# Two attention blocks of an eight-core megakernel: other PSUM banks for the last transposed scores, and another order of ScalarE, TensorE and GpSimd around them

## The chip, the cores and the metric

One Trainium2 chip, 8 cores, one launch. Each core computes one of the 8 batch elements from start to end; the cores share nothing but the weights in memory. The metric is the device time of the slowest core, in microseconds (us).

## What is computed

The reference is a chain of six layers on an activation of 8 x 128 channels x 16 x 16. Per core that is a matrix of 128 channels by 256 tokens:

```python
x = _L0_conv_ref(x, ...)                        # one-head attention over 256 tokens
x = x + _L1_conv_ref(_gn(x), ...)               # 8 heads of 16, full attention
t = _to_tokens(x)
t = t + _L2_attn_ref(_ln_t(t))                  # one-head attention, no weights
t = t + _L2_ffn_ref(_ln_t(t), ...)              # 8 experts x 512, exact gelu, top 2 gates
t = t + _L3_attn_ref(_ln_t(t), ...)             # 8 heads of 16, rope, window of 32 keys
t = t + _L3_ffn_ref(_ln_t(t), ...)              # top 2 of 8 experts x 64, and a shared one
```

The change touches the two blocks with 8 heads, called L1 (full attention) and L3 (windowed) below, and the splitting of the weights `W1` of the expert layer, which is done beside L1.

## The kernel before

Each engine has its own program, written out by hand, and semaphores join the five. Nothing is scheduled by a tool: the order of calls in the text is the order on the engine, and an engine that waits holds up all that stands behind it.

**One attention block** (`attention`, in one version per engine) works on 8 heads u = 0 to 7 over all 256 tokens. PSUM has 8 banks of 128 x 512.

- TensorE `scores(u)` (L433 in L1; L426, L428, L429 with the window's mask in L3) puts the scores, queries by keys, into a ring of three banks, 0 to 2. VectorE takes the largest score of each query from the bank (L969, tile `negmax`, semaphore `s_nm`); only then may the bank be written again.
- The largest scores go through in three groups of heads, (0, 1, 2), (3, 4, 5) and (6, 7). After a group VectorE splits the numbers into a rounded part and a rest (L974, L975, tile `shift_T`, semaphore `s_sp`). TensorE `turn_shift(g)` transposes them into bank 3 (L470). ScalarE `keep_shift(g)` copies them to SBUF (L803, tile `shift`) for the first two groups, VectorE (L979) for the third.
- TensorE `scoresT(u)` (L452; L448 is the mask in L3) computes the same scores once more, keys by queries, in a second ring of three banks, 4 to 6: head u goes to bank 4 + u % 3, so that from u = 3 on it waits for the exponential of head u - 3 (`s_E`). `shifts(u)` (L460) subtracts the largest scores on top of them by a small product. It needs its group's `shift`.
- ScalarE takes the exponential of that bank (L808, tile `ET`) and gives the bank back.
- TensorE `values(half)` (L487) multiplies four heads at a time with the values, into banks 7 and 2: the first half needs exponentials 0 to 3, the second all eight. VectorE copies the first result (L984), ScalarE the second (L818), and transposes, division, projection, residual and the next layer norm follow one after the other (L495 to L1012).

`drive` (L359) issues products of zeros whose result nobody reads; they stand where TensorE would otherwise be idle.

**The split of W1.** The expert layer multiplies by `W1` in two parts, 8 chunks of 128 x 512: ScalarE rounds a chunk (`round_W1`, L769, tile `W1_hi`) and VectorE subtracts for the rest (`rest_of_W1`, L945, tile `W1_lo`, semaphore `s_w1l`). ScalarE rounds chunks 0 to 3 ahead of the exponentials of L1, chunk 4 in the middle of them, after head 2 (L811), and chunks 5 to 7 after the block. VectorE takes chunks 0 to 2 in L1 behind the third `shift`, chunks 3 and 4 at the end of the block, 5 to 7 after the layer norm. The first product that reads them is that of the expert layer (L622), which waits for the chunk that it reads.

**GpSimd** prepares constants, then the rope weights (`cosw`, `sinw`, L319 to L324, needed in L3), is idle until the expert layer, where it adds the two halves of `h_s` (L335) and VectorE does the same for seven of the 32 tiles (L1075), and in L3 it subtracts for the rest of the last experts' weights (`ex_lo`, L352).

Of the kernel before, what the change touches and what calls it, by code (L numbers as in the profile page):

```python
# [21 lines left out]
ACT = mybir.ActivationFunctionType  # L22
# [20 lines left out]
QK_BANKS, V_BANK, V3_BANK = (1, 2), 6, 7  # L43
XC_BANKS, R2_BANKS = (0, 3), (5, 4)
S_RING, T_RING = 3, 3


RSQRT_BITS, RSQRT_SCALE = 521616403.0, 0.82407290
# [30 lines left out]
def build(nc, A, out):  # L79
    with ExitStack() as ctx:  # L80
# [6 lines left out]
        bank = [ctx.enter_context(nc.psum_tensor(f"bank{k}", [P, 512], F32)) for k in range(8)]  # L87
# [38 lines left out]
        FPC = 4  # L126
        W1_CHUNKS = FT // FPC
# [122 lines left out]
        with nc.Block() as block:  # L250
# [17 lines left out]
            def _(pool):  # L268
# [46 lines left out]

                H = HD // 2
                wide, half = [P, NT, 2, HD], [P, NT, 2, H]
                pool.wait_ge(s_l3w, 16)
                nc.gpsimd.tensor_tensor(cosw[:, :, :, :], rope[:, 0, :, None, :].broadcast_to(wide),  # L319
                                        norm_w[:, None, :, :].broadcast_to(wide), ALU.mult).then_inc(s_rope, 1)  # L320
# [34 lines left out]
            def _(pe):  # L355
                def drive(place, b):

                    for _ in range(DRIVE[place]):
                        nc.tensor.matmul(bank[b][:, 0:N], drive_in[:, 0:P], drive_in[:, :], start=True, stop=True)  # L359
# [57 lines left out]
                def attention(L, windowed, W, residual):  # L417
# [23 lines left out]

                    def scoresT(u):

                        if u >= T_RING:
                            pe.wait_ge(s_E[L], u - T_RING + 1)
                        to = bank[S_RING + 1 + u % T_RING]
                        if windowed:
                            nc.tensor.matmul(to[:, 0:2 * KEYS], identb[:, :], bandTb[:, :, :].rearrange("p t s -> p (t s)"),  # L448
                                             start=True, stop=False, skip_group_check=True)
                        for kt in range(NT):  # L450
                            cols, queries = spans(kt)
                            nc.tensor.matmul(to[:, cols], Kp[:, u, T(kt)], Qs[:, u // HPB, queries],  # L452
                                             start=(not windowed and kt == 0), stop=False, skip_group_check=True)

                    def shifts(u, g, n):
                        to = bank[S_RING + 1 + u % T_RING]
                        i = MAX_GROUPS[g].index(u)
                        for kt in range(NT):
                            cols, queries = spans(kt)
                            ins = nc.tensor.matmul(to[:, cols], picks[n][:, i, :], shift[g][:, queries],  # L460
                                                   start=False, stop=(kt == NT - 1), skip_group_check=True)
                        ins.then_inc(s_T[L], 1)
# [70 lines left out]
                    scores(5)  # L533
                    turn_shift(0)
                    drive(f"l{L}_after_turn0", 7)
                    shifted((0, 1, 2))
                    scores(6)
                    scores(7)
                    turn_shift(1)
                    drive(f"l{L}_after_turn1", 7)  # L540
                    scoresT(3)
                    scoresT(4)
                    shifted((3, 4))
                    turn_shift(2)
                    scoresT(5)
                    shifted((5,))
                    scoresT(6)
                    shifted((6,))
                    scoresT(7)
                    shifted((7,))  # L550
                    values(0, bank[7])
                    values(1, bank[2])
# [60 lines left out]
                def up(f, x):  # L613

                    pair, half = f // 2, f % 2
                    to = bank[U_BANKS[pair % len(U_BANKS)]][:, half * N:(half + 1) * N]
                    if x == "hi":
                        if half == 0 and pair >= len(U_BANKS):
                            pe.wait_ge(s_z, pair - len(U_BANKS) + 2)
                        pe.wait_ge(s_w1l, f // FPC + 1)  # L620
                        for i, w in enumerate((W1_hi, W1_lo)):
                            nc.tensor.matmul(to, w[:, f, :], XN_C[1][:, :], start=(half == 0 and i == 0), stop=False, skip_group_check=True)  # L622
                    else:
                        nc.tensor.matmul(to, W1_hi[:, f, :], XN_lo[1][:, :], start=False, stop=(half == 1),  # L624
                                         skip_group_check=True).then_inc(s_U, 1)
# [117 lines left out]
            def _(act):  # L743
# [27 lines left out]
                def attention(L, windowed, meanwhile):  # L771
# [33 lines left out]
                    def exponentials(us):  # L805
                        for u in us:
                            act.wait_ge(s_T[L], u + 1)
                            nc.scalar.activation(ET[:, u, 0:width], bank[S_RING + 1 + u % T_RING][:, 0:width], ACT.Exp,  # L808
                                                 scale=HD ** -0.5).then_inc(s_E[L], 1)
                            if L == 1 and u == 2:  # L810
                                round_W1(4)  # L811

                    keep_shift(0)
                    exponentials((0, 1, 2))
                    keep_shift(1)
                    exponentials((3, 4, 5, 6, 7))
                    act.wait_ge(s_PV[L], 2)
                    nc.scalar.copy(o_raw[:, 1, :], bank[2][:, 0:N]).then_inc(s_ov1[L], 1)  # L818
                    act.wait_ge(s_oT[L], 1)
# [80 lines left out]
            def _(dve):  # L900
# [47 lines left out]
                def attention(L, windowed):  # L948
# [30 lines left out]
                    nc.vector.tensor_copy(shift[last][0:2 * len(MAX_GROUPS[last]), :], bank[S_RING][0:2 * len(MAX_GROUPS[last]), 0:N]).then_inc(s_sh[L], 1)  # L979

                    if L == 1:
                        rest_of_W1(range(0, 3))
                    dve.wait_ge(s_PV[L], 1)
                    nc.vector.tensor_copy(o_raw[:, 0, :], bank[7][:, 0:N]).then_inc(s_ov0[L], 1)  # L984
                    for half, b in enumerate((3, 6)):
# [228 lines left out]
```

## Time and profile before

| what | us |
|---|---|
| median of 3 runs | 117.1 |
| lowest and highest run | 116.53, 117.36 |
| the profiled execution's own time | 117.15 |
| span in its profile, slowest core (core 1) | 115.4 |
| spans of the 8 cores | 114.0 to 115.4 |
| granted TensorE clock, every core | 1.00 of full speed |
| busy time of TensorE, VectorE, ScalarE, GpSimd on core 1 | 101.2, 83.9, 59.6, 33.5 |

The span runs from the first to the last instruction of a core; the execution's own time has 1.75 us more around it (start and end of the program). All times of rows are counted from the span's start. L1 fills the stretch from about 17 to 36 us, L3 that from about 82 to 100 us, and the expert layer lies between them, from about 44 to 74 us.

### The profile page before, as it was taken

The page shows a single profiled execution, that of the slowest core. Times are in us where ns is not written, and L with a number is a line of the kernel's source. Part 1 is how long each engine was busy: PE and PEld are TensorE (multiplying, and loading weights), DVE is VectorE, ACT ScalarE, POOL GpSimd, SP SyncE. Part 2 cuts the span into 40 slices and gives each one's busy share as a digit, 9 for nine tenths or more (in the row PEclk, how much of TensorE's full clock was granted, in tenths as well). Part 3 has the DMA queues.
Part 4 walks back from the last instruction along what each step waited for, and adds up shares of the span by engine and source line. Part 5 has one row for each costly group of instructions (what it writes and reads, how often), then busy time and mean ns, then how long its engine had stood idle before and what let it go on. Part 6 is the DMA issues. An engine that isn't in the chain of part 4 may idle for free.

```text
span 115.4 us, 2074 instructions; the slowest of 8 cores (114.0 to 115.4 us)
## 1 busy us (share of the span) xinstructions
PE 101.2 (88%) x731; PEld 83.6 (72%) x731; DVE 83.9 (73%) x231; ACT 59.6 (52%) x133; POOL 33.5 (29%) x72
## 2 busy tenths in 40 slices
PE   6997998698999899789989978999379799899990
PEld 4675778577867568779979957998269598678860
DVE  5734566797768978799999999169897852475761
ACT  5042007948816333579997888264376365213800
POOL 7700578000000000049997774034005400000000
PEclk9999999999999999999999999999999999999999
DMA  3698999800000000000000000000000000000001
GB/s 74 133 263 256 329 312 329 322 35 0 0 6 0 0 0 0 0 3 0 9 0 0 0 0 0 0 6 0 3 0 0 0 6 0 0 0 6 0 0 45
DMA packets 1420, 6.16 MB, mean 53 GB/s; under 512 B 305, under 2 KB 770, under 8 KB 1154
## 3 DMA queue, kind: packets, MB, share of 16 engines
q1 hardware_dynamic: 1266, 5.90, 16.8%
q10 hardware_dynamic: 144, 0.13, 0.4%
q8 instruction: 6, 0.10, 0.4%
q14 instruction: 4, 0.03, 0.1%
HBM read 5.90 MB, written 0.13 MB: 52 GB/s over the span
## 4 chain that ended last, share of the span: by engine, by line
PE 50%; DVE 34%; ACT 7%; issue 6%; POOL 1%; DVEq 0%; ACTq 0%
PE bank L629 8%; DVE z_s L1087 6%; PE bank L359 4%; PE bank L460 3%; DVE negmax L969 3%; PE bank L487 3%; PE bank L694 3%; DVE Kp L964 3%; PE bank L622 2%; PE bank L736 2%; DVE stats L997 2%; DVE Qs L961 1%; PE bank L452 1%; ACT ET L808 1%; PE bank L376 1%
## 5 line engine op out<-in xcount | busy, mean ns | idle before, releaser
L335 POOL TENSOR_TENSOR h_s<-ET 128x256 f32<-128x256 f32 x25 | 17.6, 739 | 33.4 <-ACT ET L862 32.9
L359 PE MATMUL bank<-drive_in 128*128 128x256 bf16 x171 | 24.1, 283 | 1.1 <-DVE drive_in L902 1.1
L862 ACT ACTIVATE ET<-z_s,l2w 128x512 f32<-128x512 f32 x32 | 20.3, 710 | 3.5 <-DVE z_s L1087 3.5
L359 PEld LDWEIGHTS bank<-drive_in 128*128 128x128 bf16 x171 | 17.0, 102 | 3.9 <-DVE drive_in L902 1.1
L629 PE MATMUL bank<-h_s,W 128*128 128x256 f32 x64 | 17.6, 385 | 1.8 <-DVE h_s L1075 1.4
L1087 DVE TENSOR_TENSOR z_s<-bank,PB 128x1024 f32<-128x1024 f32 (+1 forms) x17 | 18.6, 1150 | 0.0
L629 PEld LDWEIGHTS bank<-h_s,W 128*128 128x128 f32 x64 | 10.5, 188 | 3.6 <-DVE h_s L1075 2.5
L622 PE MATMUL bank<-XN_C,W_hi 128*128 128x256 f32 x32 | 12.6, 395 | 0.0
L969 DVE TENSOR_REDUCE negmax<-bank 128x2 f32<-128x512 f32 (+1 forms) x16 | 8.5, 584 | 1.9 <-PE bank L429 1.2
L624 PE MATMUL bank<-XN_lo,W_hi 128*128 128x256 f32 x32 | 8.9, 283 | 0.0
L622 PE MATMUL bank<-XN_C,W_lo 128*128 128x256 f32 x32 | 8.9, 279 | 0.0
L808 ACT ACTIVATE ET<-bank 128x512 f32<-128x512 f32 (+1 forms) x16 | 7.3, 518 | 2.7 <-PE bank L460 2.4
L622 PEld LDWEIGHTS bank<-XN_C,W_lo 128*128 128x128 f32 x32 | 6.1, 189 | 0.5
L622 PEld LDWEIGHTS bank<-XN_C,W_hi 128*128 128x128 f32 x32 | 6.0, 189 | 0.5
L460 PE MATMUL bank<-shift,pick_of 128*128 128x256 f32 (+2 forms) x32 | 5.6, 288 | 0.6 <-ACT shift L803 0.5
L452 PE MATMUL bank<-Qs,Kp 128*128 128x256 f32 (+2 forms) x32 | 6.1, 298 | 0.0
L624 PEld LDWEIGHTS bank<-XN_lo,W_hi 128*128 128x128 f32 x32 | 5.9, 188 | 0.0
L1075 DVE TENSOR_TENSOR h_s<-ET 128x256 f32<-128x256 f32 x7 | 5.8, 824 | 0.2 <-ACT ET L862 0.2
L512 PE MATMUL bank<-ident,qk_T 128*128 128x128 f32 x32 | 4.0, 275 | 2.1 <-DVE qk_T L956 2.1
L460 PEld LDWEIGHTS bank<-shift,pick_of 128*128 128x128 f32 x32 | 4.4, 189 | 1.4 <-ACT shift L803 1.4
L512 PEld LDWEIGHTS bank<-ident,qk_T 128*128 128x128 f32 x32 | 3.4, 140 | 2.6 <-issue 2.0
L352 POOL TENSOR_TENSOR ex_lo<-exw,ex_hi 128x512 fp32r<-128x512 f32 (+1 forms) x3 | 2.9, 1011 | 8.2 <-ACT ex_hi L881 8.2
(261 smaller groups left out, 205.9 us busy)
## 6 DMA issues: line engine op xcount, KB each, us to landing
W<-in_W SPq DMA_DIRECT2D x2, 2048.0 KB, 16.0
exw<-in_exw SPq DMA_DIRECT2D x1, 836.0 KB, 19.1
l3w<-in_l3w SPq DMA_DIRECT2D x1, 304.0 KB, 4.6
l1w<-in_l1w SPq DMA_DIRECT2D x1, 256.5 KB, 5.6
xs<-in_x ACTq DMA_DIRECT2D x1, 128.0 KB, 2.3
out<-XN_T SPq DMA_DIRECT2D x1, 128.0 KB, 1.7
wd<-in_wd SPq DMA_DIRECT2D x1, 64.5 KB, 2.1
Sdown<-in_Sdown SPq DMA_DIRECT2D x1, 32.0 KB, 19.9
```

Of the source, the lines that this page charges most:

```text
L335: nc.gpsimd.tensor_tensor(h_s[:, f % H_RING, :], g_s[:, f % G_RING, 0, :], g_s[:, f % G_RING, 1, :], ALU.add).then_inc(s_hp, 1)
L359: nc.tensor.matmul(bank[b][:, 0:N], drive_in[:, 0:P], drive_in[:, :], start=True, stop=True)
L452: nc.tensor.matmul(to[:, cols], Kp[:, u, T(kt)], Qs[:, u // HPB, queries], start=(not windowed and kt == 0), stop=False, skip_group_check= ...
L460: ins = nc.tensor.matmul(to[:, cols], picks[n][:, i, :], shift[g][:, queries], start=False, stop=(kt == NT - 1), skip_group_check=True)
L512: ins = nc.tensor.transpose(bank[3 + 2 * t + g][:, T(2 * kind + b)], qk_T[:, t, kind, first:first + HPB, :, :].rearrange("p h r d -> p (h ...
L622: nc.tensor.matmul(to, w[:, f, :], XN_C[1][:, :], start=(half == 0 and i == 0), stop=False, skip_group_check=True)
L624: nc.tensor.matmul(to, W1_hi[:, f, :], XN_lo[1][:, :], start=False, stop=(half == 1), skip_group_check=True).then_inc(s_U, 1)
L629: nc.tensor.matmul(bank[7][:, 0:N], W2[:, f, :], h_s[:, f % H_RING, :], start=(f == 0), stop=(f == FT - 1)).then_inc(s_D, 1)
L808: nc.scalar.activation(ET[:, u, 0:width], bank[S_RING + 1 + u % T_RING][:, 0:width], ACT.Exp, scale=HD ** -0.5).then_inc(s_E[L], 1)
L862: nc.scalar.activation(g_s[:, f % G_RING, :, :], z_s[:, f // 2 % Z_RING, f % 2, :, :], ACT.Gelu, bias=b1[:, f:f + 1]).then_inc(s_g, 1)
L969: nc.vector.tensor_reduce(negmax[:, :, u], bank[u % S_RING][:, 0:width].rearrange("p (t k) -> p t k", t=NT), AX.X, ALU.max, negate=True).t ...
L1087: nc.vector.tensor_tensor(z_s[:, pair % Z_RING, tiles, :, :], up[:, tiles, :, :].broadcast_to(shape), PB[:, None, :, :].broadcast_to(shape ...
```

## The change

Five edits, the first three in both blocks or in L1, the last two in the split of W1.

1. The transposed scores of heads 6 and 7 go to banks 0 and 1, those of the score ring, and wait for the largest scores of heads 6 and 7 instead of the exponentials of heads 3 and 4 (L1 and L3).
2. TensorE's order (L1 and L3): `scores(6)` stands in front of the first group's shifts, `scoresT(5)` in front of `turn_shift(2)`, `scoresT(7)` in front of the shifts of head 6.
3. ScalarE's order in L1 alone: the second `keep_shift` stands behind two exponentials instead of three.
4. ScalarE rounds chunk 4 of W1 behind all exponentials of L1, not after the third.
5. GpSimd subtracts for chunks 0 and 1 of W1, each behind one group's split of VectorE in L1 and all ahead of the rope weights; VectorE keeps chunk 2 there. The expert layer's first product waits for all 8 chunks.

```diff
+SPARE_T = (6, 7)
+T_BANKS = (4, 5, 6, 4, 5, 6, 0, 1)
...
+                for c in range(2):
+                    pool.wait_ge(s_sp[1], c + 1)
+                    pool.wait_ge(s_w1h, c + 1)
+                    nc.gpsimd.tensor_tensor(W1_lo[:, FPC * c:FPC * (c + 1), :], W1[:, FPC * c:FPC * (c + 1), :],
+                                            W1_hi[:, FPC * c:FPC * (c + 1), :], ALU.subtract).then_inc(s_w1l, 1)
                 pool.wait_ge(s_l3w, 16)
...
                     def scoresT(u):
 
-                        if u >= T_RING:
+                        if u in SPARE_T:
+                            pe.wait_ge(s_nm[L], u + 1)
+                        elif u >= T_RING:
                             pe.wait_ge(s_E[L], u - T_RING + 1)
-                        to = bank[S_RING + 1 + u % T_RING]
+                        to = bank[T_BANKS[u]]
...
+                    scores(6)
                     shifted((0, 1, 2))
-                    scores(6)
                     scores(7)
...
+                    scoresT(5)
                     turn_shift(2)
-                    scoresT(5)
                     shifted((5,))
                     scoresT(6)
+                    scoresT(7)
                     shifted((6,))
-                    scoresT(7)
                     shifted((7,))
...
-                        pe.wait_ge(s_w1l, f // FPC + 1)
+                        pe.wait_ge(s_w1l, W1_CHUNKS)
...
-                            if L == 1 and u == 2:
-                                round_W1(4)
 
                     keep_shift(0)
-                    exponentials((0, 1, 2))
+                    exponentials((0, 1) if L == 1 else (0, 1, 2))
                     keep_shift(1)
-                    exponentials((3, 4, 5, 6, 7))
+                    exponentials((2, 3, 4, 5, 6, 7) if L == 1 else (3, 4, 5, 6, 7))
+                    if L == 1:
+                        round_W1(4)
...
                     if L == 1:
-                        rest_of_W1(range(0, 3))
+                        rest_of_W1(range(2, 3))
```

`shifts` and the exponentials read the same table of banks. Line numbers of the changed kernel are 2 to 9 higher.

ScalarE in L1, from the first kept shift to the copy of the second result (`shift0` and `shift1` are the kept shifts of the first two groups, `ET` the exponentials, `W1_hi` a rounded chunk). Before:

```order
L803 CAST shift0<-bank3 6x256
L808 ACTIVATE ET<-bank4 128x512
L808 ACTIVATE ET<-bank5 128x512
L808 ACTIVATE ET<-bank6 128x512
L769 CAST W1_hi<-W1 128x512
L803 CAST shift1<-bank3 6x256
L808 ACTIVATE ET<-bank4 128x512
L808 ACTIVATE ET<-bank5 128x512
L808 ACTIVATE ET<-bank6 128x512
L808 ACTIVATE ET<-bank4 128x512
L808 ACTIVATE ET<-bank5 128x512
```

ScalarE at the same place with the change:

```order
L812 CAST shift0<-bank3 6x256
L817 ACTIVATE ET<-bank4 128x512
L817 ACTIVATE ET<-bank5 128x512
L812 CAST shift1<-bank3 6x256
L817 ACTIVATE ET<-bank6 128x512
L817 ACTIVATE ET<-bank4 128x512
L817 ACTIVATE ET<-bank5 128x512
L817 ACTIVATE ET<-bank6 128x512
L817 ACTIVATE ET<-bank0 128x512
L817 ACTIVATE ET<-bank1 128x512
L778 CAST W1_hi<-W1 128x512
```

One exponential and one rounding no longer stand ahead of `shift1`; the last two exponentials read banks 0 and 1, and the rounding comes after them.

TensorE in L1, from the transposed shifts of the third group to the first values; L452 is `scoresT`, L460 the shifts with the number of their group, L487 the values. Before:

```order
L470 MATMUL bank3<-ident,shift_T2 4x128 [waits l1_shift_kept,l1_shift_split]
L470 MATMUL bank3<-ident,shift_T2 4x128
L452 MATMUL bank6<-Qs,Kp 128x256 [waits l1_exp]
L452 MATMUL bank6<-Qs,Kp 128x256
L460 MATMUL bank6<-shift1,pick_of_3 128x256 [waits l1_shift_kept]
L460 MATMUL bank6<-shift1,pick_of_3 128x256
L452 MATMUL bank4<-Qs,Kp 128x256 [waits l1_exp]
L452 MATMUL bank4<-Qs,Kp 128x256
L460 MATMUL bank4<-shift2,pick_of_2 128x256 [waits l1_shift_kept]
L460 MATMUL bank4<-shift2,pick_of_2 128x256
L452 MATMUL bank5<-Qs,Kp 128x256 [waits l1_exp]
```

TensorE at the same place with the change (L461, L479 and L469 are the same three functions):

```order
L461 MATMUL bank6<-Qs,Kp 128x256 [waits l1_exp]
L461 MATMUL bank6<-Qs,Kp 128x256
L479 MATMUL bank3<-ident,shift_T2 4x128 [waits l1_shift_kept,l1_shift_split]
L479 MATMUL bank3<-ident,shift_T2 4x128
L469 MATMUL bank6<-shift1,pick_of_3 128x256 [waits l1_shift_kept]
L469 MATMUL bank6<-shift1,pick_of_3 128x256
L461 MATMUL bank0<-Qs,Kp 128x256 [waits l1_negmax]
L461 MATMUL bank0<-Qs,Kp 128x256
L461 MATMUL bank1<-Qs,Kp 128x256 [waits l1_negmax]
L461 MATMUL bank1<-Qs,Kp 128x256
L469 MATMUL bank0<-shift2,pick_of_2 128x256 [waits l1_shift_kept]
L469 MATMUL bank0<-shift2,pick_of_2 128x256
```

Head 5's `scoresT` moved ahead of the transposes; those of heads 6 and 7 stand together and wait for `l1_negmax` instead of `l1_exp`. The number of products between the first of these rows and the values is the same.

## Rows read from the trace of the kernel before

**Rows 1.** The chain of waits, 24 to 36 us: start us, us, what.

```profile
25.96 1.58 ACT ET L808 x3
...
27.54 0.50 ACT W_hi L769
```

**Rows 2.** The timeline of ScalarE in L1: start us, us, what, idle before.

```profile
25.01 0.36 ACT L803 CAST shift<-bank 6x256 fp32r<-6x256 f32 x1 [1.06 <-PE bank L470]
...
27.92 0.36 ACT L803 CAST shift<-bank 6x256 fp32r<-6x256 f32 x1
...
28.87 2.56 ACT L808 ACTIVATE ET<-bank 128x512 f32<-128x512 f32 x5 [0.59 <-PE bank L460]
```

**Rows 3.** The timeline of TensorE in L1.

```profile
24.59 0.38 PE L470 MATMUL bank<-ident,shift_T 128*6 128x128 f32 x2
...
26.79 0.38 PE L470 MATMUL bank<-ident,shift_T 128*6 128x128 f32 x2
...
27.15 0.72 PE L452 MATMUL bank<-Qs,Kp 128*128 128x256 f32 x4
...
28.33 0.74 PE L460 MATMUL bank<-shift,pick_of 128*128 128x256 f32 x4 [0.46 <-ACT shift L803]
...
30.69 1.93 PE L487 MATMUL bank<-ET,vall 128*32 128x256 f32 x32
```

**Rows 4.** The timeline of VectorE in L1.

```profile
24.45 1.88 DVE L969 TENSOR_REDUCE negmax<-bank 128x2 f32<-128x512 f32 x3
...
26.57 0.17 DVE L975 TENSOR_TENSOR shift_T<-negmax,shift_T 128x6 f32<-128x6 f32 x1
...
28.00 0.17 DVE L974 CAST shift_T<-negmax 128x4 fp32r<-128x4 f32 x1
...
28.20 0.17 DVE L975 TENSOR_TENSOR shift_T<-negmax,shift_T 128x4 f32<-128x4 f32 x1
```

**Rows 5.** The tile W_lo: duration ns min/median/max, first and last start us, forms.

```profile
L622 PEld LDWEIGHTS bank<-XN_C,W_lo x32: 187/189/193, 44.3 to 65.8; 128*128 128x128 f32 x32
...
L945 DVE TENSOR_TENSOR W_lo<-W,W_hi x8: 668/683/687, 29.7 to 40.7; 128x512 fp32r<-128x512 f32 x8
```

**Rows 6.** GpSimd by groups (busy us, mean ns), then its timeline around 19 us.

```profile
L352 POOL TENSOR_TENSOR ex_lo<-exw,ex_hi 128x512 fp32r<-128x512 f32 x2 | 2.5, 1277 | 8.2 <-ACT ex_hi L881 8.2
...
18.94 0.32 POOL L319 TENSOR_TENSOR cosw<-l3w 128x64 f32<-128x64 f32 x1
...
19.82 0.25 POOL L324 TENSOR_TENSOR sinw<-l3w 128x32 f32<-128x32 f32 x1
```

**Rows 7.** The timelines of GpSimd and VectorE in L3, 87 to 91 us.

```profile
87.90 2.94 POOL L352 TENSOR_TENSOR ex_lo<-exw,ex_hi 128x512 fp32r<-128x512 f32 x3 [8.23 <-ACT ex_hi L881]
...
88.58 0.63 DVE L974 CAST shift_T<-negmax 128x6 fp32r<-128x6 f32 x1
...
89.24 1.18 DVE L975 TENSOR_TENSOR shift_T<-negmax,shift_T 128x6 f32<-128x6 f32 x1
```

**Rows 8.** The timelines of TensorE and ScalarE in L3, 90 to 94 us.

```profile
90.70 0.49 PE L359 MATMUL bank<-drive_in 128*128 128x256 bf16 x3
...
91.31 0.88 PE L460 MATMUL bank<-shift,pick_of 128*128 128x160 f32 x6
...
92.04 0.31 PE L426 MATMUL bank<-bandb,identb 128*128 128x320 bf16 x1
...
92.38 0.31 PE L426 MATMUL bank<-bandb,identb 128*128 128x320 bf16 x1
...
92.72 0.38 PE L470 MATMUL bank<-ident,shift_T 128*6 128x128 f32 x2
...
93.13 0.36 ACT L803 CAST shift<-bank 6x256 fp32r<-6x256 f32 x1 [0.25 <-PE bank L470]
```

**Rows 9.** The timeline of VectorE in the expert layer, core 1, then core 2.

```profile
58.86 1.68 DVE L1075 TENSOR_TENSOR h_s<-ET 128x256 f32<-128x256 f32 x1
...
58.58 0.98 DVE L1075 TENSOR_TENSOR h_s<-ET 128x256 f32<-128x256 f32 x1
```

More of the change, by code:

```diff
@@ L455, in shifts @@
                     def shifts(u, g, n):
-                        to = bank[S_RING + 1 + u % T_RING]
+                        to = bank[T_BANKS[u]]
                         i = MAX_GROUPS[g].index(u)
@@ L807, in exponentials @@
                             act.wait_ge(s_T[L], u + 1)
-                            nc.scalar.activation(ET[:, u, 0:width], bank[S_RING + 1 + u % T_RING][:, 0:width], ACT.Exp,
+                            nc.scalar.activation(ET[:, u, 0:width], bank[T_BANKS[u]][:, 0:width], ACT.Exp,
                                                  scale=HD ** -0.5).then_inc(s_E[L], 1)
-                            if L == 1 and u == 2:
-                                round_W1(4)
                     keep_shift(0)
-                    exponentials((0, 1, 2))
+                    exponentials((0, 1) if L == 1 else (0, 1, 2))
                     keep_shift(1)
-                    exponentials((3, 4, 5, 6, 7))
+                    exponentials((2, 3, 4, 5, 6, 7) if L == 1 else (3, 4, 5, 6, 7))
+                    if L == 1:
+                        round_W1(4)
                     act.wait_ge(s_PV[L], 2)
```

## The prediction

> **What bounds the kernel now.** I read the chain of waits first, then the timelines of the engines where the chain passes L1 and L3. In L1 the chain goes through ScalarE: three exponentials from 25.96 to 27.54, and right behind them 0.50 us of rounding a chunk of W1 [rows 1]. Only then comes the second kept shift, at 27.92 [rows 2], though its transposes were done long before: they began at 26.79 [rows 3], and the first kept shift started 0.42 us after its own transposes (24.59, then 25.01) [rows 2, 3]. So the second shift could have been copied at 27.21, and it is 0.71 us late because of its place in ScalarE's order. TensorE sits idle for it: its shifts of heads 3 and 4 start at 28.33, 0.41 us after the copy starts [rows 2, 3]. From there TensorE has no gap until the values at 30.69 [rows 3]. Everything behind the values (transposes, division, projection, layer norm) hangs on them one after another, so what is won there is won for the end of the kernel.
>
> **L1, the second shift.** With the change it stands behind two exponentials. One lasts a third of 1.58 us, 0.53 [rows 1]; the first starts at 25.96, and as `scores(6)` now stands in front of the first shifts I let it start 0.06 later (below), so that two end at 27.08. The shift is then bound by its transposes. Those wait for VectorE's split of the second group, which ends at 26.57 + 0.17 = 26.74 [rows 4], and TensorE begins them at 26.79 as before, having one product pair in front of them that only fills idle time. The copy starts at 27.21, not 27.92. The shifts of heads 3 and 4 may start 0.41 later, at 27.62, if TensorE has put `scoresT(3)` and `scoresT(4)` behind it; they need exponentials 0 and 1, both done by 27.08, and took from 27.15 to about 27.63 [rows 3]. So the shifts start at 27.63 instead of 28.33: 0.70 us earlier.
>
> **L1, from there to the values.** TensorE has the same instructions in between, 30.69 - 28.33 = 2.36 us [rows 3], so the first values would start at 29.99. The question is whether they are kept supplied. Heads 6 and 7 had to wait for exponentials 3 and 4; now they wait for their largest scores, the last of which VectorE has before it starts the third split at 28.00 [rows 4]; that wait is gone. What is late next are the exponentials. Five took 2.56 us, 0.51 each, the first 0.54 after its shifts (28.33, then 28.87) [rows 2, 3]. With the change exponential 3 starts at 27.63 + 0.54 = 28.17. As `scoresT(7)` now stands in front of the shifts of head 6, these start some 0.57 us ahead of the values, at 29.42, and exponential 6 0.50 later, at 29.92; exponential 7 ends at 29.92 + 2 x 0.51 = 30.94. The first half of the values ends at 29.99 + 0.97 (half of 1.93 [rows 3]) = 30.96. So the second half waits about 0.05 us for its last exponential. L1's gain so far is 0.70 - 0.05 = 0.65 us.
>
> **L1, the split of W1.** ScalarE's rounding of chunk 4 moves from the chain to the place behind exponential 7, 30.94 to about 31.5; ScalarE's next work is the copy of the second result, which waits for the values' end at about 31.9, so it is covered. VectorE gives away two chunks of 0.68 us [rows 5]; they stood where it waits for the first values, and with the values earlier all three would have been just in the way, so this protects the gain and adds nothing. The wait for all 8 chunks costs nothing: the last one began at 40.7, the first product that reads W1 loads at 44.3 [rows 5], and both move together.
>
> GpSimd pays 1.28 us for such a chunk (the same form, 128 x 512 fp32) [rows 6]. Chunk 0 starts after the first group's split at about 24.6 and ends at 25.9, before the next split: no cost. Chunk 1 starts at about 26.81 and ends at 28.08, and behind it come the rope weights, some 1.13 us in all (18.94 to 19.82 + 0.25) [rows 6], now until about 29.2. VectorE's third split starts at 28.00 [rows 4], so they meet. What such a meeting costs is seen in L3: under GpSimd's `ex_lo`, 87.90 to 90.84, the same two instructions take 0.63 and 1.18 us instead of 0.17 [rows 4, 7], and each ends where an instruction of GpSimd ends (87.90 + 1.28 = 89.18 against 89.21). The reductions from PSUM beside them are not slowed. So the first of the split would end at about 28.11 and the second with the first rope weight, at about 28.42, instead of 28.37. Bounds: nothing, or held until GpSimd is done at 29.2, 0.85 us. As TensorE with its new order comes to the third transposes at about 28.46 anyway, I take the value near the lower end, 0.05 us. Behind this wait TensorE has everything up to the values. L1 gains 0.65 - 0.05 = 0.60 us.
>
> The Trainium skill ("SBUF — State Buffer", section "SBUF: two separate sides") calls the port pair that VectorE shares with GpSimd an exclusive lock, taken for a whole instruction by whichever starts first. The rows of L3 agree that the loser waits for a whole instruction, and speak against this edit. By that rule with GpSimd's next instruction winning each time, the split would be held for the upper bound above.
>
> **L3.** ScalarE's order is unchanged here and there is no W1, so only TensorE's order counts. Before, it is idle between the drive products, begun at 90.70, and the first shifts at 91.31, waiting for ScalarE's copy; then follow scores 6 and 7, 0.34 us apart (92.04, 92.38), and the second transposes at 92.72 [rows 8]. Moving `scores(6)` into the gap takes 0.34 us out of that stretch and may push the shifts back by 0.06 (drive products end early enough) to 0.22 (they end at 91.19 as drawn). The transposes come 0.28 to 0.12 us earlier. ScalarE was idle for 0.25 us before the second shift at 93.13 [rows 8], so the shift can come up to 0.25 earlier, less the 0.06 to 0.22 by which its three exponentials start late: 0.03 to 0.19. From there to the values TensorE is full, as in L1, and the second half again waits some hundredths for its last exponential. I take 0.15. In L1 the same push is harmless, since ScalarE would have waited for the transposes until 27.21 anyway.
>
> **The sum.** 0.60 + 0.15 = 0.75 us less. Against the profiled execution's own 117.15 (span 115.4 and 1.75 around it) that gives 116.40 us; the median of the runs is 117.1, so the two stand alike. That is 0.6% of the time. About 1% is what a measurement of this kernel can tell from no change.
>
> **Rivals.**
> - *The expert layer wins its meeting too.* Outside the change there is one of the same kind: VectorE's first `h_s` there takes 1.68 us on cores 0, 1, 3 and 5 and 0.98 or 0.99 on 2, 4, 6 and 7 [rows 9], 0.70 us apart, by which instruction of GpSimd it gets in behind. The late cores 1 and 3 set the time and both are of the slow kind. The change doesn't alter the distances in that layer, but its parts start at other moments, and if the late cores fall to the short side, the time is 117.15 - 0.75 - 0.70 = 115.70. For it: it already differs from core to core, and the lowest run is 116.53. Against: two cores must flip at once. Chance 0.17.
> - *The third split is held by all of GpSimd's run.* It ends 0.85 us later, and the values of L1 start about where they did before; L1's gain is near 0 and L3's stays: 117.0. For it: the stall of 1.18 us [rows 7]. Against: there each instruction got in at the end of one of GpSimd's. Chance 0.12.
> - *Slower: one more meeting lost in the expert layer.* VectorE has six more `h_s` there, all beside GpSimd. If the shifted phase makes two of them miss their turn as the first does on core 1, each costs 0.70, and 117.15 - 0.75 + 1.40 = 117.80. It turns slower from the second miss on. On all eight cores only the first misses, which speaks against it. Chance 0.06.
> - *The change doesn't do what it says.* ScalarE's second shift is bound by something later than its transposes, and both blocks stay as they were: 117.1. The rows of L1 leave no such thing. Chance 0.03.
>
> **How the numbers follow.** The forecast has 0.62, with its own range of 116.0 to 116.8 (L1 0.35 to 0.85, L3 0 to 0.2, and the spread of medians). The range of 115.6 to 117.0 takes in the first two rivals and leaves out the slower one. Faster by over 1%, under 115.93: the first rival's 0.17 and 0.10 from the lower end of the forecast, 0.27. Slower by over 1%, over 118.27: 0.04, as the slower rival reaches that only with a third miss or a slow chip. Within 1%: 0.69.
>
> **What would show it.** In the profile of the changed kernel, counted from the same events: the second kept shift of L1 starts 2.2 us after the first, not 2.9; the shifts of heads 3 and 4 follow 0.41 later; TensorE has no gap of over 0.1 us up to the values, which start 5.0 to 5.1 us after the first kept shift, not 5.7; the third split takes 0.2 to 0.6 us, not more; in L3 the second kept shift starts about 2.1 us after the first, not 2.23. The forecast is wrong if the third split holds TensorE by over 0.2 us, if the second half of the values waits for its exponentials by more than 0.2, or if the number of long `h_s` on the late cores changes.

## The result, and the profile after

The changed kernel takes 115.75 us (median of 6 runs, 115.69 to 116.05) against 117.14 before, a ratio of 0.9897 with a 95% interval of 0.9874 to 0.9919: 1.0% faster, 0.95 to 1.48 us. The forecast was 116.4 us in a range of 115.6 to 117.0. The profiled execution took 115.69 us, its slowest core (core 4) 114.0. Two runs, one of the kernel before (124.48 us) and one of e8 below (122.70 us, four of its cores at a granted clock of 0.83 to 0.87), fell into a slower state that the ratios leave out; without them the two medians are 117.10 and 115.17.

A difference of two slowest cores mixes the change with two things that it doesn't touch: the first kept shift of L1 comes at 23.97 to 25.01 us on the cores of these two profiles, a scatter from the start of the kernel, and the first `h_s` of the expert layer has its two lengths [rows 9] on other cores each time. Of the 1.44 us between the two slowest cores, 0.33 is the first of these: 25.01 on core 1 before, 24.68 on core 4 after. So I cut every core's span at ScalarE's own rows and compare the pieces: from the first kept shift of L1 to the second; to the copy of the second result (`o_raw`); from there to the first kept shift of L3 ("the middle"); in L3 the first two pieces again. Timeline of ScalarE, core 1 of the kernel before, the cuts that [rows 2, 8] do not show, and the first exponentials of L3:

```profile
32.69 0.37 ACT L818 COPY o_raw<-bank 128x256 f32<-128x256 f32 x1 [1.27 <-PE bank L487]
...
90.90 0.36 ACT L803 CAST shift<-bank 6x256 fp32r<-6x256 f32 x1 [2.35 <-PE bank L470]
91.79 1.09 ACT L808 ACTIVATE ET<-bank 128x320 f32<-128x320 f32 x3 [0.53 <-PE bank L460]
...
97.34 0.37 ACT L818 COPY o_raw<-bank 128x256 f32<-128x256 f32 x1 [0.82 <-PE bank L487]
```

Timeline of ScalarE, core 4 of the changed kernel, L1, and below it L3:

```profile
24.68 0.36 ACT L812 CAST shift<-bank 6x256 fp32r<-6x256 f32 x1 [1.05 <-PE bank L479]
25.64 1.09 ACT L817 ACTIVATE ET<-bank 128x512 f32<-128x512 f32 x2 [0.60 <-PE bank L469]
26.88 0.36 ACT L812 CAST shift<-bank 6x256 fp32r<-6x256 f32 x1 [0.16 <-PE bank L479]
27.15 3.49 ACT L817 ACTIVATE ET<-bank 128x512 f32<-128x512 f32 x6
30.52 0.62 ACT L778 CAST W_hi<-W 128x512 fp32r<-128x512 f32 x1
31.83 0.37 ACT L827 COPY o_raw<-bank 128x256 f32<-128x256 f32 x1 [0.68 <-PE bank L496]
```

```profile
89.77 0.36 ACT L812 CAST shift<-bank 6x256 fp32r<-6x256 f32 x1 [2.35 <-PE bank L479]
90.66 1.10 ACT L817 ACTIVATE ET<-bank 128x320 f32<-128x320 f32 x3 [0.53 <-PE bank L469]
91.67 0.36 ACT L812 CAST shift<-bank 6x256 fp32r<-6x256 f32 x1
...
95.95 0.37 ACT L827 COPY o_raw<-bank 128x256 f32<-128x256 f32 x1 [0.82 <-PE bank L496]
```

In L1 the second kept shift starts 26.88 - 24.68 = 2.20 us after the first, before 27.92 - 25.01 = 2.91 [rows 2]. The copy comes after 31.83 - 24.68 = 7.15, before 32.69 - 25.01 = 7.68. In L3 the pieces are 91.67 - 89.77 = 1.90 against 2.23 [rows 8], and 6.18 against 6.44. The middle, where nothing was to change, is 89.77 - 31.83 = 57.94 against 58.21. On the eight cores of a run these pieces agree within 0.03 us, the middle (taken apart by the length of the first `h_s`) within 0.08, which is far finer than the whole time. The experiments are read by them; each piece is the mean over the cores, and each ratio stands beside runs of the kernel before on the same chip (medians 116.96 to 117.15):

| kernel | L1: to second shift | L1: to copy | middle, short / long `h_s` | L3: to second shift | L3: to copy | median us |
|---|---|---|---|---|---|---|
| before | 2.91 | 7.69 | 57.53 / 58.21 | 2.23 | 6.44 | 117.14 |
| changed | 2.21 | 7.15 | 57.29 / 57.95 | 1.90 | 6.18 | 115.75 |
| e1, W1 on VectorE | 2.21 | 7.15 | 57.53 / 58.22 | 1.90 | 6.18 | 116.27 |
| e2, two fillers | 2.21 | 7.15 | 57.53 / 58.19 | 1.89 | 6.17 | 116.45 (one run) |
| e3, ScalarE's order alone | 2.20 | 7.21 | 57.53 / 58.18 | 2.23 | 6.44 | 116.54 |
| e4, banks and TensorE's order | 2.91 | 7.84 | 57.52 / 58.19 | 1.89 | 6.18 | 116.93 (one run) |
| e5, head 6 first | 2.21 | 7.24 | 57.29 / 57.95 | 1.89 | 6.29 | 116.31 (one run) |
| e6, last rests gated | 2.20 | 7.15 | 56.53 / 57.19 | 1.90 | 6.18 | 115.55 (one run) |
| e7, chunks ungated | 2.20 | 7.15 | 57.28 / 57.95 | 1.90 | 6.18 | 116.61 (one run) |
| e8, last rests behind | 2.21 | 7.15 | 56.52 / 57.19 | 1.89 | 6.18 | 115.25 |
| e9, and first turn early | 2.21 | 7.16 | none / 56.57 | 2.54 | 6.82 | 115.16 |
| e10, one filler | 2.20 | 7.15 | 57.30 / 57.95 | 1.89 | 6.17 | 115.58 (one run) |
| e11, filler before `h_s` | 2.21 | 7.15 | 56.52 / 57.20 | 1.89 | 6.17 | 115.22 |

So the change gave 0.54 us in L1, 0.26 in L3 and 0.25 in the middle, 1.05 us in all; the measured ratio's interval holds that. TensorE in L1 of the changed kernel (timeline, core 4), the rows that answer to [rows 3]:

```profile
26.46 0.38 PE L479 MATMUL bank<-ident,shift_T 128*6 128x128 f32 x2 [0.16 <-DVE shift_T L984]
...
26.82 0.72 PE L461 MATMUL bank<-Qs,Kp 128*128 128x256 f32 x4
27.37 0.67 PE L469 MATMUL bank<-shift,pick_of 128*128 128x256 f32 x4
...
28.13 0.38 PE L479 MATMUL bank<-ident,shift_T 128*4 128x128 f32 x2
...
29.69 2.08 PE L496 MATMUL bank<-ET,vall 128*32 128x256 f32 x32
```

The shifts of heads 3 and 4 start 0.49 us after the copy of the second shift starts (before 0.41), and the values 5.01 us after the first kept shift, before 5.68 [rows 2, 3]. But the values' row is 2.08 us long, before 1.93: it contains the wait for the last exponentials. In L3 that row grew less (TensorE, before, then changed):

```profile
95.98 1.29 PE L487 MATMUL bank<-ET,vall 128*32 128x160 f32 x32
```

```profile
94.49 1.40 PE L496 MATMUL bank<-ET,vall 128*32 128x160 f32 x32
```

VectorE and GpSimd beside TensorE in L1, answering to [rows 4]:

```profile
27.64 0.17 DVE L983 CAST shift_T<-negmax 128x4 fp32r<-128x4 f32 x1
27.84 0.23 DVE L984 TENSOR_TENSOR shift_T<-negmax,shift_T 128x4 f32<-128x4 f32 x1
```

```profile
24.29 1.27 POOL L323 TENSOR_TENSOR W_lo<-W,W_hi 128x512 fp32r<-128x512 f32 x1 [5.62 <-DVE shift_T L984]
26.49 1.29 POOL L323 TENSOR_TENSOR W_lo<-W,W_hi 128x512 fp32r<-128x512 f32 x1 [0.92 <-DVE shift_T L984]
27.74 0.32 POOL L326 TENSOR_TENSOR cosw<-l3w 128x64 f32<-128x64 f32 x1
```

GpSimd's chunk 1 runs from 26.49 to 27.78 and the first rope weight to 28.06; VectorE's third split takes 0.17 and 0.23 us, the second of them to 28.07. It waited for the rope weight and lost 0.06 us: 0.23 instead of 0.17.

### The profile page after: what moved, and what is told of

The parts are those of the page before. It is cut to its first block, busy times and chain, and to the rows that moved or that the text cites. A ratio compares the mean times of both kernels' runs of the same rounds, so it can differ in the third digit from the quotient of the medians.

```text
span 114.0 us, 2076 instructions; the slowest of 8 cores (112.9 to 114.0 us)
## 1 busy us (share of the span) xinstructions
PE 100.3 (88%) x731; PEld 83.2 (73%) x731; DVE 82.5 (72%) x229; ACT 59.6 (52%) x133; POOL 36.9 (32%) x74
## 4 chain that ended last, share of the span: by engine, by line
PE 49%; DVE 37%; issue 6%; ACT 5%; POOL 1%; DVEq 0%; ACTq 0%
PE bank L638 8%; DVE z_s L1096 6%; DVE negmax L978 4%; PE bank L366 4%; PE bank L496 3%; PE bank L469 3%; PE bank L703 3%; DVE Kp L973 3%; PE bank L631 2%; PE bank L461 2%; PE bank L745 2%; DVE stats L1006 2%; DVE Qs L970 1%; DVE shift_T L984 1%; DVE qk_T L965 1%
## 5 line engine op out<-in xcount | busy, mean ns | idle before, releaser
L461 PE MATMUL bank<-Qs,Kp 128*128 128x256 f32 (+2 forms) x32 | 5.7, 295 | 0.0
L469 PE MATMUL bank<-shift,pick_of 128*128 128x256 f32 (+2 forms) x32 | 5.3, 286 | 0.0
L461 PEld LDWEIGHTS bank<-Qs,Kp 128*128 128x128 f32 x32 | 4.8, 192 | 0.0
```

## The experiments

**e1: the W1 chunks back on VectorE.** The changed kernel, with

```diff
-                for c in range(2):
-                    pool.wait_ge(s_sp[1], c + 1)
...
-                        rest_of_W1(range(2, 3))
+                        rest_of_W1(range(0, 3))
```

> The changed kernel, but VectorE takes chunks 0 to 2 of W1 in L1 again and GpSimd none. Counted from ScalarE's first kept shift of L1 to its copy of the second result: 7.69 us before, 7.15 changed; from that copy to the first kept shift of L3 58.21 or 57.53 before (by the length of the first h_s), 57.95 or 57.30 changed; in L3 6.44 before, 6.18 changed. My theory: the 0.25 us that the middle lost came from VectorE's program being two instructions shorter, which moved a pause of 0.24 us ahead of the rotation's sum (L1111) off the chain; so with the two instructions back the middle is 58.2 or 57.5 again, L1 is 7.15 to 7.35 (VectorE's three chunks end just about when the first values are ready) and L3 6.18. Rival: the pause belongs to what GpSimd had done by then, or to a meeting of the two engines that depends on the moment; then the middle stays at 57.95 or 57.30 or something between.

Measured: 116.27 us, ratio to before 0.9945 (0.9926 to 0.9965). The middle is back at 57.53 and 58.22, L1 and L3 keep all their gain. VectorE's timeline in L1 (core 1):

```profile
28.64 1.87 DVE L949 TENSOR_TENSOR W_lo<-W,W_hi 128x512 fp32r<-128x512 f32 x3
30.58 0.42 DVE L988 COPY o_raw<-bank 128x256 f32<-128x256 f32 x1
```

Three chunks end at 30.51 and the copy of the first result starts at 30.58; L1 is not longer for it. So edit 5 is worth 0.25 us, and none of it lies where the edit was made.

**e2 and e10: two fillers, one filler.** Memsets of one column into a tile that nobody reads, in VectorE's program behind the expert layer, where it is idle:

```diff
+                for k in range(2):
+                    nc.vector.memset(filler[:, k:k + 1], 0.0)
                 dve.wait_ge(s_xT[2], 1)
```

> The changed kernel with two memsets of one column added to VectorE's program behind the expert layer, where it is idle for 2.6 us; they write a tile that nobody reads. If the place of an instruction in VectorE's program makes the pause ahead of the rotation's sum, it comes back: 0.24 us more, middle 58.2 or 57.5. If GpSimd's chunks or the moment make it, the middle stays at 57.95 or 57.30. L1 7.15 and L3 6.18 either way.

> The changed kernel with one memset of one column in VectorE's program behind the expert layer, where e2 had two. If the pause ahead of the rotation's sum needs exactly the old distance from the start of VectorE's program, the middle stays at 57.95 or 57.30 with one; if any shift of its place in one direction brings it, 58.2 or 57.5. L1 7.15, L3 6.18.

With two the middle is 57.53 or 58.19, as before; with one it is 57.30 or 57.95, as with the change. The place in question is the sum of the rotation ahead of L3 (L1111). The chain of waits there, before, then with the change (start us, us, what):

```profile
80.85 0.19 DVE nfac L233
81.04 0.15 issue
81.19 0.42 DVE rotation L1111
```

```profile
79.97 0.19 DVE nfac L235
80.16 0.33 DVE rotation L1120
```

Before, 0.15 us of "issue" stand between VectorE's step and the sum, though all that the sum needs was done; with the change the sum starts while the step's tail is still drawn. The same two instructions in the timelines of VectorE, core 1, with two fillers, then with one:

```profile
80.38 0.19 DVE L236 SCALAR_TENSOR_TENSOR nfac<-ntmp 128x34 f32<-128x34 f32 x1
80.72 0.43 DVE L1123 TENSOR_TENSOR rotation<-rotation 128x256 f32<-128x256 f32 x1 [0.15 <-issue]
```

```profile
79.60 0.19 DVE L236 SCALAR_TENSOR_TENSOR nfac<-ntmp 128x34 f32<-128x34 f32 x1
79.71 0.42 DVE L1122 TENSOR_TENSOR rotation<-rotation 128x256 f32<-128x256 f32 x1
```

The starts lie 0.34 us apart with two, 0.11 with one. VectorE's program is two instructions shorter in the changed kernel, and two instructions put back ahead of this place bring the pause back, whatever they do; one doesn't. GpSimd's work is that of the changed kernel in e2, so it isn't the cause. The traces of all 13 kernels agree: where the pause is there on every core (before, e1 to e4), 157 of VectorE's instructions (waits not counted) stand ahead of the sum; where it is absent on every core (the changed kernel, e5 to e11), 155 or 156 do. Why the number matters stays open.

**e3: ScalarE's order alone**, in the kernel before (edits 3 and 4, L1 only):

```diff
-                            if L == 1 and u == 2:
-                                round_W1(4)
...
-                    exponentials((0, 1, 2))
+                    exponentials((0, 1) if L == 1 else (0, 1, 2))
                     keep_shift(1)
-                    exponentials((3, 4, 5, 6, 7))
+                    exponentials((2, 3, 4, 5, 6, 7) if L == 1 else (3, 4, 5, 6, 7))
+                    if L == 1:
+                        round_W1(4)
```

> The kernel before with ScalarE's order of L1 alone (second shift behind two exponentials, rounding of chunk 4 behind all of them). Theory A, by my prediction's sum: all of L1's gain is in this edit, since heads 6 and 7 would find exponentials 3 and 4 done when TensorE comes to them; and as the shifts of head 6 do not stand behind the scores of head 7, the last exponentials come sooner than in the whole change: second shift 2.2 us after the first, L1 6.95 to 7.15. Theory B: the other banks are needed for it, because the ring makes TensorE wait: L1 7.35 to 7.6. Middle 58.2 or 57.5 (VectorE's program has its old length), L3 6.44.

Measured: 116.54 us, ratio 0.9974 (0.9949 to 0.9998). L1 is 7.21, between the two bands and 0.06 from the first: 0.48 of L1's 0.54 us are in these two edits, which no run has apart. TensorE, core 1:

```profile
27.30 0.66 PE L460 MATMUL bank<-shift,pick_of 128*128 128x256 f32 x4
28.03 0.38 PE L470 MATMUL bank<-ident,shift_T 128*4 128x128 f32 x2
...
29.81 1.93 PE L487 MATMUL bank<-ET,vall 128*32 128x256 f32 x32
```

The four shifts of heads 3 and 4 start at 27.30 and the transposes of the third group at 28.03, not some 0.57 later, as before (28.33 to 28.90): TensorE waits 0.16 us for VectorE's third split, which ends at 27.97 (timeline of VectorE):

```profile
27.61 0.17 DVE L974 CAST shift_T<-negmax 128x4 fp32r<-128x4 f32 x1
27.81 0.16 DVE L975 TENSOR_TENSOR shift_T<-negmax,shift_T 128x4 f32<-128x4 f32 x1
```

That is what theory A left out. From there to the values it runs without a wait for the ring, so the banks are not needed for this gain of L1.

**e4: banks and TensorE's order**, the changed kernel with the chunks on VectorE as in e1 and with

```diff
-                    exponentials((0, 1) if L == 1 else (0, 1, 2))
+                    exponentials((0, 1, 2))
                     keep_shift(1)
...
```

and the rounding of chunk 4 after the third exponential again.

> The changed kernel without ScalarE's new order and without GpSimd's chunks: the banks and TensorE's order are left. Theory A: L1 has nothing from it, 7.6 to 7.85, the second shift 2.9 us after the first; L3 has all of its gain, 6.18, second shift 1.9 after the first. Theory B: L1 has about half of its gain, 7.4. Middle 58.2 or 57.5.

L1 is 7.84, 0.15 us longer than before, and L3 has all of its 0.26. In L1 the values' row shows why (TensorE, core 1):

```profile
30.29 2.08 PE L491 MATMUL bank<-ET,vall 128*32 128x256 f32 x32
```

It is 2.08 us long as in the changed kernel: the shifts of head 6 behind the scores of head 7 make the last exponentials late. Theory A holds, at the edge of its band.

**e5: head 6 first.** The changed kernel with the shifts of head 6 in front of `scoresT(7)`:

```diff
                     scoresT(6)
-                    scoresT(7)
                     shifted((6,))
+                    scoresT(7)
                     shifted((7,))
```

> The changed kernel with the shifts of head 6 in front of the transposed scores of head 7 again (the rest of TensorE's order stays). In the changed kernel the values' row is 0.15 us longer than before, since the second half waits for the last exponentials, whose shifts stand behind head 7's scores. Theory A (the order of these two is that price): the values' row is 1.93 to 1.98 us, L1 7.00 to 7.10 instead of 7.15. Theory B: TensorE then waits for VectorE's third kept shift instead, which head 7's scores hid, and loses as much: L1 7.10 to 7.25, L3 6.18 to 6.30.

Theory B is right: 7.24 and 6.29. The values' row is 1.93 us again, but TensorE stands 0.2 us longer in front of the shifts of head 6 (core 1):

```profile
28.59 0.40 PE L461 MATMUL bank<-Qs,Kp 128*128 128x256 f32 x2
29.02 0.51 PE L469 MATMUL bank<-shift,pick_of 128*128 128x256 f32 x2
...
29.92 1.93 PE L496 MATMUL bank<-ET,vall 128*32 128x256 f32 x32
```

VectorE's third kept shift ends at 28.96, and the shifts start at 29.02. The order of the change costs 0.15 us at the values and saves 0.23 here (29.69 against 29.92, after the same first kept shift at 24.68), since the scores of head 7 fill that wait.

**e7: chunks ungated.** The changed kernel with

```diff
-                    pool.wait_ge(s_sp[1], c + 1)
```

> The changed kernel, in which GpSimd's two chunks of W1 wait only for ScalarE's rounding, not for VectorE's splits of L1: they run from about 0.3 us after ScalarE's first chunk, some 2.5 us on end, with the rope weights behind them. If a meeting costs what the rows of L3 show, the first split of L1 (two instructions) is held to the ends of GpSimd's instructions and takes 0.6 to 1.6 us instead of 0.35: the stretch from the first scores to the first kept shift is that much longer, total 0.3 to 1.2 us more. If the split only meets them at the end, under 0.2.

VectorE's first split of L1, then GpSimd (core 2):

```profile
23.98 0.88 DVE L982 CAST shift_T<-negmax 128x6 fp32r<-128x6 f32 x1
24.90 0.23 DVE L983 TENSOR_TENSOR shift_T<-negmax,shift_T 128x6 f32<-128x6 f32 x1
```

```profile
22.29 2.54 POOL L322 TENSOR_TENSOR W_lo<-W,W_hi 128x512 fp32r<-128x512 f32 x2 [3.48 <-ACT W_hi L777]
24.78 0.34 POOL L325 TENSOR_TENSOR cosw<-l3w 128x64 f32<-128x64 f32 x1
```

The split takes 0.88 and 0.23 us instead of 0.17 and 0.17, the first of them to 24.86, just after GpSimd's second chunk. From the first maximum to the first kept shift every core takes 3.52 to 3.55 us, with the gate 2.77: 0.77 us more. Total 116.61 in one run. That is the price of the meeting that the gates avoid.

**e6, e8 and e9: the meeting in L3.** GpSimd's `ex_lo` holds VectorE's first split there in both kernels [rows 7]. e6 lets each of its three instructions wait for one split (`s_sp[3]` at c + 1), e8 all of them for the third:

```diff
+                pool.wait_ge(s_sp[3], 3)
                 for c, cols in enumerate(EX_CHUNKS):
```

> The changed kernel, in which GpSimd's three subtractions of L3 (ex_lo) each wait for one of VectorE's three splits, as its chunks of W1 do in L1. If GpSimd's instructions hold VectorE's splits, the first split of L3 takes 0.17 and 0.17 us instead of 0.62 and 1.18, and the stretch from L1's copy to L3's first kept shift is 1.45 us shorter (56.5 or 55.85); the later splits meet the moved instructions and lose 0.1 to 0.5 of it, L3 6.25 to 6.7. If the 0.62 and 1.18 have another cause, nothing changes.

> The changed kernel, in which GpSimd's three subtractions of L3 (ex_lo) all wait for VectorE's third split. They are needed only behind the next layer norm, some 10 us later. If the meeting of the first split is real, the middle is 1.45 us shorter (56.5 or 55.85), L3 stays at 6.18, the tail at 18.0: 114.3 to 114.5 us. If another cause holds the split, 115.75.

The meeting is real. VectorE in e8 (core 4):

```profile
87.88 0.17 DVE L984 CAST shift_T<-negmax 128x6 fp32r<-128x6 f32 x1
88.08 0.17 DVE L985 TENSOR_TENSOR shift_T<-negmax,shift_T 128x6 f32<-128x6 f32 x1
```

The split takes 0.17 and 0.17 us, 1.46 less than in the changed kernel (0.62 and 1.18; before 0.63 and 1.18 [rows 7]). Yet the middle is only 0.76 shorter, 57.19 against 57.95; both expectations had 1.45. e8 takes 115.25 us, ratio to before 0.9838 (0.9816 to 0.9860), an interval below that of the change (0.9874 to 0.9919). In e6 the later splits were not held either, against what I expected (VectorE, then GpSimd, core 7):

```profile
89.80 0.17 DVE L984 CAST shift_T<-negmax 128x6 fp32r<-128x6 f32 x1
90.00 0.17 DVE L985 TENSOR_TENSOR shift_T<-negmax,shift_T 128x6 f32<-128x6 f32 x1
```

```profile
88.27 1.27 POOL L360 TENSOR_TENSOR ex_lo<-exw,ex_hi 128x512 fp32r<-128x512 f32 x1 [9.11 <-DVE shift_T L985]
90.24 1.28 POOL L360 TENSOR_TENSOR ex_lo<-exw,ex_hi 128x512 fp32r<-128x512 f32 x1 [0.70 <-DVE shift_T L985]
```

GpSimd's first instruction ended at 89.54, before the second split at 89.80, and its second at 91.52, before the third split at 91.58. e9 asks where the other 0.7 us went; it is e8 with TensorE's first transposes of L3 in front of the scores of heads 4 and 5:

```diff
+                    if L == 3:
+                        turn_shift(0)
                     scores(4)
                     scores(5)
-                    turn_shift(0)
+                    if L == 1:
+                        turn_shift(0)
```

> The kernel of e8 with TensorE's first transposes of the shifts (turn_shift(0)) of L3 put in front of the scores of heads 4 and 5. In e8 the first split of L3 is 1.46 us shorter but the middle only 0.75: I hold that the rest went to TensorE, which comes to the transposes 0.7 us after the split is done, behind scores that it could give later. Then the middle is another 0.4 to 0.7 us shorter than e8's 57.19 or 56.52, that is 56.5 to 56.8 or 55.8 to 56.1, and of that up to 0.3 may come back in L3 (6.18 to 6.5), where the scores of heads 4 and 5 are later. Total 114.6 to 115.0. Rival: the first shift has to wait for ScalarE's or TensorE's other work all the same, or L3 gives it all back: total as e8, 115.25.

The middle is another 0.62 us shorter, and L3 gives back 0.64: 6.82 instead of 6.18. 115.16 us, ratio 0.9841 (0.9816 to 0.9865), as e8: the rival holds. So in e8 the transposes waited behind scores on TensorE, and with the split free it is TensorE's own work that bounds L3: what goes later comes back later. e8 is the version to keep: by the pieces it is 0.76 us shorter than the changed kernel.

**e11: a filler in front of the first `h_s`**, on e8:

```diff
+                            if f == DVE_SUMS[0]:
+                                nc.vector.memset(filler[:, 0:1], 0.0)
                             nc.vector.tensor_tensor(h_s[:, f % H_RING, :], g_s[:, f % G_RING, 0, :], g_s[:, f % G_RING, 1, :],
```

> The kernel of e8 with one memset of one column (it writes a tile that nobody reads) right in front of VectorE's first h_s in the expert layer. That h_s takes 0.98 or 1.68 us, changing from core to core and run to run. If the long form comes from asking just when one of GpSimd's instructions ends (the two forms start within 0.02 us of one another), a request some 0.07 later falls to one side always: 0.9 to 1.0 on all eight cores, the middle 56.5 on all, and the slowest core about 0.6 earlier: 114.5 to 114.8 us. If the memset itself is held by the same meeting, or the form is decided elsewhere, the two forms stay, and the time is e8's, 115.25; all eight long would be 115.3.

Both forms stay, on four cores each; 115.22 us, ratio 0.9855 (0.9832 to 0.9879). VectorE on core 2:

```profile
54.90 3.48 DVE L1100 TENSOR_TENSOR z_s<-bank,PB 128x1024 f32<-128x1024 f32 x3
58.30 1.67 DVE L1088 TENSOR_TENSOR h_s<-ET 128x256 f32<-128x256 f32 x1
58.33 0.06 DVE L1087 MEMSET filler<- 128x1 f32 x1
```

The memset was not held; it takes 0.06 us beside either form. But the filler didn't do what it was for, as far as the trace shows: `h_s` is drawn as starting 0.08 us before the end of the `z_s` ahead of it (54.90 + 3.48 = 58.38), as in e8 without a filler, and not 0.07 later. So the theory is neither shown nor refuted, and what decides between the two forms stays open.

## Why the prediction was right, and where not

- **The second shift of L1** was to come 0.71 us earlier, with TensorE and all behind it: 0.70, and e3 shows that it needs ScalarE's order alone. TensorE's shifts of heads 3 and 4 came only 0.63 us earlier: 2.69 us after the first kept shift (24.68 to 27.37), before 3.32. The prediction let the transposed scores of heads 3 and 4 take 0.48 us ahead of them; they took 0.55 (26.82 to 27.37). From these shifts to the values the prediction had 2.36 us and 0.05 for the third split, and the trace shows 2.32. So the values start about where the forecast had them (5.01 us after the first kept shift) by two misses that cancel, which is luck.
- **The last exponentials** were sized at 0.05 us and cost 0.15 (2.08 against 1.93 us), as e4 and e5 show, because of head 7's scores in front of head 6's shifts. That term was too small, and it is why L1 gave 0.54, not 0.60.
- **The third split** was to meet GpSimd and lose 0.05 us: it lost 0.06, but L1 lost nothing by it, as e1, without the meeting, has the same L1. The second rival, in which GpSimd holds the split to the end of its run, didn't come. Nor did it in e7, where nothing gates GpSimd: the split's first instruction ended at 24.86, 0.03 us after the chunk that ran, and not behind the rope weights; the whole meeting cost 0.77 us. The Trainium skill ("SBUF — State Buffer", section "SBUF: two separate sides") calls the port pair that the two engines share a lock, held for a whole instruction. e7 agrees: the split waits to the end of an instruction.
- **L3** was sized at 0.15 and gave 0.26, above its own range of 0 to 0.2. Three terms were off. The push by `scores(6)`, taken as 0.06 to 0.22 us, was nothing, as the first exponentials start 0.89 us after the first kept shift in both kernels (89.77 to 90.66; before 90.90 to 91.79). The cap of 0.25 us, ScalarE's idle time as drawn, didn't hold: the second shift came 0.34 us earlier and starts at 91.67, 0.09 before the drawn end of the exponentials (90.66 + 1.10). And 0.08 us were lost behind it, with 0.11 more in the values' row (1.40 against 1.29), where the prediction allowed some hundredths. The second shift stands ahead of the first product that the new banks concern, so its 0.34 us come from TensorE's order. No run has the banks without the order, so what they give by themselves isn't shown.
- **The W1 chunks** were costed at "protects the gain and adds nothing" in L1. e1 shows that they don't protect it either. The step that failed outright is the one behind it: that moving two instructions off VectorE costs or gives nothing elsewhere. They gave 0.25 us some 50 us later, by their number. No rival had it.
- **The expert layer's `h_s`** (the first and third rivals): the slowest core of the profile after has the long form still, the next one (core 1, 113.7 us) the short, where before both late cores had the long. That is the change on the late cores that the prediction named as a sign. The count went from four cores to four, and no other `h_s` got longer. It adds scatter of up to 0.7 us to one core's time, and isn't the cause of the gain of the pieces, which are read apart by form.

So the forecast named 0.75 us for the two blocks, they gave 0.80 with several misses that nearly cancel, and 0.25 more came from where it had looked for nothing. By the pieces the time would be 117.15 - 1.05 = 116.10 us. The measured 115.75 is lower, below the forecast's own range of 116.0 to 116.8; in the profiled executions the earlier start of L1 on the slowest core (0.33 us) makes most of that difference. It lies in the stated range only by the room left for the first rival, which isn't the cause. That part is luck.

## What to carry to other kernels

A copy whose input has long been ready belongs ahead of the longer work that happens to stand in front of it; here that move, with the rounding put behind, gave 0.48 of the 1.05 us. When engines share work, let the helper start right behind the other engine's short instructions that need SBUF, not at any time when it is free. And cut the spans at fixed instructions on each core before comparing totals: pieces agree within some hundredths of a microsecond where totals scatter by one.

## What the runs showed of the hardware that was not expected

- A pause of 0.24 us in VectorE's program comes and goes with the number of instructions ahead of it: there with none taken away (before, e1) or with two taken and two fillers added (e2), absent with two taken and none or one added (157 in one case, 155 or 156 in the other). Whether it is an edge in how the program is fetched was not tried. The Trainium skill ("Runtime: NRT & Kernel Launch", section "Instruction fetch mechanics") says that an engine's program is refilled in blocks of 256 instructions and that crossing an edge is mostly hidden; the pause could be a part that isn't, but no run here shows where an edge lies.
- VectorE's reductions from PSUM ran at their usual length beside GpSimd (three in 1.89 us in e7, 1.88 before [rows 4]), while its two small SBUF instructions waited for the end of a GpSimd instruction of 1.28 us (e7: 0.88 against 0.17).
- The first `h_s` takes 0.96 to 1.00 or 1.66 to 1.72 us by core and run, in kernels whose programs are the same there, and with a filler in front of it both lengths stay. It ends 0.28 us after the end of an `h_s` of GpSimd: on core 2 before at 59.56 after one that ends at 59.28, on core 1 at 60.54 after one that ends at 60.25, the second that ended while it waited. So in the long form GpSimd's next instruction got in first once.
